# Layer 0 quantised feed-forward: gate and up one tile earlier, clips moved, a quarter of the last butterfly level moved to TensorE

**Profile.** One profiled execution on the slowest core, in us unless ns is written; L12 is line 12 of the kernel. 1 busy time (PEld: TensorE's weight loads), 2 busy tenths in 40 slices (PEclk: granted clock), 3 DMA queues, 4 the chain that ended last, 5 costly groups with the idle time before them and its releaser, 6 DMA issues. The chain is left out here.

```text
span 1580.3 us, 29321 instructions
## 1 busy us (share of the span) xinstructions
PE 1356.6 (86%) x7991; PEld 851.3 (54%) x7992; DVE 1048.1 (66%) x2409; ACT 793.6 (50%) x2354; POOL 633.8 (40%) x658
## 2 busy tenths in 40 slices
PE   6889996777689787999979999988995899969993
PEld 3555553455444353665455666564873666645662
DVE  5898986788569747223647888855344888863224
ACT  4667673576510045331108888822442888833330
POOL 3112420999577232771011111112545664214661
PEclk8999998899899789999989999967997999988997
DMA  5130001400100040896200000410552111412224
GB/s 185 49 113 23 19 12 63 155 0 0 37 17 0 9 157 11 250 296 202 67 26 23 27 22 22 168 52 27 146 143 77 52 50 33 173 55 64 83 83 167
DMA packets 96447, 124.80 MB, mean 79 GB/s; under 512 B 11117, under 2 KB 76464, under 8 KB 96112
## 3 DMA queue, kind: packets, MB, share of 16 engines
q1 hardware_dynamic: 85760, 95.80, 19.0%
q0 software_dynamic: 10608, 28.07, 6.2%
HBM read 91.31 MB, written 33.43 MB: 79 GB/s over the span
## 5 line engine op out<-in xcount | busy, mean ns | idle before, releaser
L717 ACT ACTIVATE l0a_prob<-l0a_ps_s,l0a_neg_max 128x128 f32<-128x128 f32 x512 | 137.6, 398 | 72.6 <-DVE l0a_neg_max L559 67.0
L717 ACT ACTIVATE l2a_prob<-l2a_ps_s,l2a_neg_max 128x128 f32<-128x128 f32 x512 | 138.4, 401 | 26.8 <-DVE l2a_neg_max L559 22.0
L1160 ACT ACTIVATE l3a_prob<-l3a_ps_s,l3a_neg_max 128x256 f32<-128x256 f32 x256 | 104.3, 481 | 33.5 <-DVE l3a_neg_max L1074 31.8
L219 POOL TENSOR_TENSOR ln_rstd<-ln_var_eps,minus_half 128x4 f32<-128x4 f32 (+1 forms) x14 | 23.1, 1656 | 240.4 <-POOLq L183 208.6
L559 DVE TENSOR_REDUCE l2a_neg_max<-l2a_ps_s 128x4 f32<-128x512 f32 x128 | 85.6, 683 | 19.4 <-PE l2a_ps_s L815 18.5
L502 POOL TENSOR_TENSOR l2a_k_head<-l2a_kT,head_of_row 128x512 f32<-128x512 f32 x32 | 33.1, 1053 | 157.8 <-DMA l2a_kT<-k_rows 157.8
L568 DVE COPY l0a_probT<-l0a_ps_t 128x512 f32<-128x512 f32 x128 | 84.5, 681 | 14.5 <-PE l0a_ps_t L827 14.4
L1074 DVE TENSOR_REDUCE l3a_neg_max<-l3a_ps_s 128x2 f32<-128x512 f32 x128 | 84.0, 679 | 12.9 <-PE l3a_ps_s L1211 12.0
L559 DVE TENSOR_REDUCE l0a_neg_max<-l0a_ps_s 128x4 f32<-128x512 f32 x128 | 85.3, 682 | 9.9 <-PE l0a_ps_s L815 9.1
L502 POOL TENSOR_TENSOR l0a_k_head<-l0a_kT,head_of_row 128x512 f32<-128x512 f32 x32 | 32.6, 1040 | 139.7 <-DMA l0a_kT<-k_rows 139.7
L1819 PE MATMUL l1a_ps_y<-l1a_kv,l1a_tap 128*128 128x512 f32 x192 | 84.1, 601 | 3.7 <-POOL l1a_kv L1791 3.7
(11 more groups left out here) (475 smaller groups left out, 3529.6 us busy)
## 6 DMA issues: line engine op xcount, KB each, us to landing
l1f_w_gu<-in_l1f_w_gu SPq DMA_DIRECT2D x32, 352.0 KB, 6.2
expert_results<-zeros SPq DMA_DIRECT2D x1, 8320.0 KB, 26.3
l1f_got<-expert_results SPq DMA_DIRECT2D x16, 512.0 KB, 4.4
expert_results<-l2f_y_sb SPq DMA_DIRECT2D x47, 128.0 KB, 1.7
l1f_w_d<-in_l1f_w_d SPq DMA_DIRECT2D x32, 176.0 KB
l2f_w_gu_all<-in_l2f_w_gu SPq DMA_DIRECT2D x1, 4096.0 KB, 13.9
l3f_w_gu_all<-in_l3f_w_gu SPq DMA_DIRECT2D x1, 4096.0 KB, 14.8
l3f_got<-expert_results SPq DMA_DIRECT2D x16, 256.0 KB, 5.1
```

The costliest lines, as they stand in the source:

```text
L717: last = act.activation(prob[4 * c + j][:, r * P:r * P + P], ps_s[j][:, r * P:r * P + P], ACT.Exp, bias=neg_max[:, j, r:r + 1])
L1160: last = act.activation(prob[4 * c + j][:, m * D:m * D + D], ps_s[j][:, m * D:m * D + D], ACT.Exp, bias=neg_max[:, j, m:m + 1])
```

**Timings so far.**

| what | value |
|---|---|
| median of 3 runs | 1571.68 us (1566.96 to 1581.73) |
| profiled execution: its time, its span | 1582.08 us, 1580.3 us |
| PE, DVE, ACT, POOL busy over the whole span | 86%, 66%, 50%, 40% |
| this stage, products of tiles 0 to 15 on DVE | 274.8 to 395.7 us (starts) |
| window 330 to 390 us: PE, DVE, ACT, POOL busy | 47.72, 50.86, 41.91, 57.87 of 60 us |
| granted TensorE clock in that window | 1.00 |
| DMA share in that window | 0.00 |

**Reference program.**

```python
def act_quant(x):                       # 8 bits, per token
    scale = 128 / clip(max(abs(x), axis=-1), 1e-5)
    return clip(round(x * scale), -128, 127) / scale
def bitlinear(x, w):   return einsum('bsh,oh->bso', act_quant(x), weight_quant(w))       # ternary weights
def h_bitlinear(x, w): return einsum('bsh,oh->bso', act_quant(fwht(x)), weight_quant(w)) # 1024-point Walsh-Hadamard
gate, up = bitlinear(x, w_gate), bitlinear(x, w_up)
return h_bitlinear(silu(gate) * up, w_down)
x = x + _L0_ffn_ref(_layernorm(x), w_gate, w_up, w_down)
```

**Patch.** Gate and up run three tiles ahead of the tile in hand instead of two; PE has gate between the two halves of `turn_mixed` and up behind the transform. x is clipped by ACT with a Relu (the sign and the offset are put back in the copy of the turned x) instead of by DVE. The rounded h stays in PSUM, and DVE's clip of it reads PSUM. ACT's rounding, clipping and normalising of later x tiles stand ahead of `round_h`, its copy of the turned x behind it. On POOL the last level covers six of eight 128-column blocks; the pair of blocks left is added and subtracted by PE, by accumulating two multiplications of 256 columns each with [H, H] and [H, -H].

```diff
 # POOL
+                even, odd = pairs(prod[u][:, 0:6 * P], P)
+                high, low = pairs(mixed[u][:, 0:6 * P], P)
+                pool.tensor_tensor(high, even, odd, ALU.add)
+                pool.tensor_tensor(low, even, odd, ALU.subtract).then_inc(mixed_done, 1)
...
 # DVE
-                dve.tensor_scalar(xq[:, :], xr[:, :], MAGIC, 127.0, ALU.subtract, ALU.min).then_inc(xq_done, 1)
...
-                dve.tensor_scalar(hq[:, :], rounded[:, :], MAGIC, 127.0, ALU.subtract, ALU.min).then_inc(hq_done, 1)
+                dve.tensor_scalar(hq[:, :], ps_f[:, :], MAGIC, 127.0, ALU.subtract, ALU.min).then_inc(hq_done, 1)
...
             def tile(t, u):
-                if ahead(t, 3):
-                    clip_x(t + 3)
                 if ahead(t, 2):
                     gate_times_up(t + 2, u)
-                scale_h(t, u)
                 if ahead(t, 4):
                     measure_x(t + 4, u)
+                scale_h(t, u)
...
 # ACT
+                act.activation(xq[:, :], xr[:, :], ACT.Relu, bias=clip_at[:, :], scale=-1.0).then_inc(xq_done, 1)
...
-                act.activation(xqT[u][:, :, :].rearrange("p c t -> p (c t)"), ps_xqT, ACT.Copy).then_inc(xqT_done, 1)
+                act.activation(xqT[u][:, :, :].rearrange("p c t -> p (c t)"), ps_xqT(t), ACT.Identity, bias=top_level[:, :],
+                               scale=-1.0).then_inc(xqT_done, 1)
...
-                if after(t, 1):
-                    act.wait_ge(hq_done, t)
-                act.activation(rounded[:, :], ps_f[:, :], ACT.Identity, bias=magic[:, :], scale=b_rec[:, :])\
+                act.activation(ps_f[:, :], ps_f[:, :], ACT.Identity, bias=magic[:, :], scale=b_rec[:, :])\
                     .then_inc(round_done, 1)
...
             def tile(t, u):
                 copy_mixedT(t, 0)
                 copy_mixedT(t, 1)
-                if ahead(t, 2):
-                    silu(t + 2, u)
+                if ahead(t, 3):
+                    silu(t + 3, 1 - u)
                 if after(t, 1):
                     copy_hqT(t - 1, 0)
+                if ahead(t, 4):
+                    round_x(t + 4, u)
+                if after(t, 1):
                     copy_hqT(t - 1, 1)
-                if ahead(t, 3):
-                    copy_xqT(t + 3, 1 - u)
+                if ahead(t, 4):
+                    clip_x(t + 4)
+                if ahead(t, 5):
+                    norm(t + 5, 1 - u)
                 round_h(t)
                 if ahead(t, 4):
-                    round_x(t + 4, u)
-                if ahead(t, 5):
-                    norm(t + 5, 1 - u)
+                    copy_xqT(t + 4, u)
...
 # PE
                     if after(t, 1):
-                        pe.wait_ge(round_done, t)
-                for c in range(half * NF // 2, (half + 1) * NF // 2):
-                    last = pe.matmul(ps_f[:, c * P:c * P + P], mixedT[:, c * P:c * P + P], had[:, :], start=True, stop=True)
+                        pe.wait_ge(hq_done, t)
+                for c in range(half * NF // 2, (half + 1) * NF // 2 - 2 * half):
+                    pe.matmul(ps_f[:, c * P:c * P + P], mixedT[:, c * P:c * P + P], had[:, 0, :], start=True, stop=True)
                 if half:
+                    for n in range(2):
+                        last = pe.matmul(ps_f[:, 6 * P:8 * P], mixedT[:, (6 + n) * P:(7 + n) * P],
+                                         had[:, n:n + 2, :].rearrange("p n c -> p (n c)"), start=(n == 0), stop=(n == 1))
                     last.then_inc(had_put, 1)
...
             def tile(t, u):
-                for half in range(2):
-                    turn_mixed(t, u, half)
-                    if ahead(t, 2):
-                        gate_up(t + 2, u, half)
+                turn_mixed(t, u, 0)
+                if ahead(t, 3):
+                    gate_up(t + 3, 1 - u, 0)
+                turn_mixed(t, u, 1)
                 for half in range(2):
                     transform(t, half)
                     if after(t, 1):
                         turn_hq(t - 1, half)
                 if ahead(t, 3):
-                    turn_xq(t + 3, 1 - u)
+                    gate_up(t + 3, 1 - u, 1)
+                if ahead(t, 4):
+                    turn_xq(t + 4, u)
                 if after(t, 1):
                     down(t - 1)
```

More of the change, by code:

```diff
@@ L143, in __init__ @@
         self.ffn_raw = [self.sb(f"ffn_raw{n}", [P, KC * FF], F32, self.early) for n in range(3)]
-        self.had = self.sb("had_matrix", [P, P], F32, self.early)
+        self.had = self.sb("had_matrix", [P, 3, P], F32, self.early)
         self.w_int = [self.sb(f"w_int{n}", [P, KC * FF], BF16, self.early) for n in range(3)]
@@ L321, in load_ahead @@
     elif b == 3:
-        sp.dma_start(core.had[:, :], core.dram["had"]).then_inc(core.had_in, 16)
+        sp.dma_start(core.had[:, 0:2, :], core.dram["had"].unsqueeze(1).broadcast_to([P, 2, P])).then_inc(core.had_in, 16)
         sp.dma_start(core.skip[:, :], core.dram["skip"].rearrange("(p a) -> p a", a=1)).then_inc(core.conv_in, 16)
@@ L1305, in hadamard_ffn @@
         had = core.had
-        magic = sb("magic", [P, 1])
+        magic, clip_at, top_level = (sb(n, [P, 1]) for n in ("magic", "clip_at", "top_level"))
         xn = [sb(f"xn{u}", [P, D]) for u in range(2)]
@@ L1311, in hadamard_ffn @@
         xqT = [sb(f"xqT{u}", [P, KC, P], BF16) for u in range(2)]
-        a_max, a_rec = [sb(f"a_max{u}", [P, 1]) for u in range(2)], sb("a_rec", [P, 1])
+        a_max, a_rec = ([sb(f"{n}{u}", [P, 1]) for u in range(2)] for n in ("a_max", "a_rec"))
         deq = [sb(f"deq{u}", [P, 2]) for u in range(2)]
@@ L1316, in hadamard_ffn @@
         gate = sb("gate", [P, FF])
-        prod = [sb(f"prod{u}", [P, FF]) for u in range(2)]
+        levels = [sb(f"levels{u}", [P, 2 * FF]) for u in range(2)]
+        prod, mixed = ([b[:, n * FF:n * FF + FF] for b in levels] for n in range(2))
         fly = sb("fly", [P, FF])
-        mixed = [sb(f"mixed{u}", [P, FF]) for u in range(2)]
         mixedT = sb("mixedT", [P, FF])
-        rounded = sb("rounded", [P, FF])
         hq = sb("hq", [P, FF], BF16)
@@ L1329, in hadamard_ffn, with ps_xqT @@
         ps_hqT = ps_q[:, 0:D].bitcast(BF16)
-        ps_xqT = ps_q[:, 0:P].bitcast(BF16)
+        first_xqT, later_xqT = (ps[:, 0:P].bitcast(BF16) for ps in (ps_q, ps_g))
+        def ps_xqT(t):
+            return first_xqT if isinstance(t, int) and t < 4 else later_xqT
         ps_y = ps_q[:, D:2 * D]
@@ L1339, in hadamard_ffn @@
             "rstd_done", "shift_done", "normed", "x_scaled", "x_rounded"))
-        zeroed = sem("zeroed")
+        zeroed, had_ready = sem("zeroed"), sem("had_ready")
         block = st.enter_context(nc.Block())
@@ L1352, in _ @@
             pool.memset(core.zeros[:, :], 0.0).then_inc(zeroed, 1)
-            pool.memset(magic[:, :], MAGIC).then_inc(const_done, 1)
+            for n, value in ((magic, MAGIC), (clip_at, MAGIC + 127.0), (top_level, 127.0)):
+                pool.memset(n[:, :], value).then_inc(const_done, 1)
             def butterflies(t, u):
@@ L1358, in butterflies, with pairs @@
                 if after(t, 2):
[L1359 to L1366, removed]
+                    pool.wait_ge(mixT_put, 2 * t - 2)
+                def pairs(m, width):
+                    v = m.rearrange("p (a two c) -> p a two c", two=2, c=width)
+                    return v[:, :, 0, :], v[:, :, 1, :]
+                even, odd = pairs(prod[u], W4)
+                high, low = pairs(fly[:, :], W4)
+                pool.tensor_tensor(high, even, odd, ALU.add)
+                pool.tensor_tensor(low, even, odd, ALU.subtract)
+                pool.drain()
+                even, odd = pairs(fly[:, :], 2 * P)
+                pool.tensor_tensor(pairs(prod[u], 2 * P)[0], even, odd, ALU.add)
+                pool.tensor_tensor(levels[u][:, :].rearrange("p (n c) -> p n c", c=2 * P)[:, 1:8:6, :], even, odd, ALU.subtract)
+                pool.drain()
+                even, odd = pairs(prod[u][:, 0:6 * P], P)
+                high, low = pairs(mixed[u][:, 0:6 * P], P)
+                pool.tensor_tensor(high, even, odd, ALU.add)
+                pool.tensor_tensor(low, even, odd, ALU.subtract).then_inc(mixed_done, 1)
             over_tiles(pool, butterflies)
@@ L1381, in measure_x @@
                 dve.drain()
[L1382 to L1387, removed]
-                if after(t, 1):
-                    dve.wait_ge(xqT_put, t)
-                dve.tensor_scalar(xq[:, :], xr[:, :], MAGIC, 127.0, ALU.subtract, ALU.min).then_inc(xq_done, 1)
+                if after(t, 2):
+                    dve.wait_ge(x_rounded, t - 1)
+                dve.reciprocal(a_rec[u][:, :], a_max[u][:, :]).then_inc(x_scaled, 1)
+                for n in range(2):
+                    dve.tensor_scalar(deq[u][:, n:n + 1], w_mean[:, n:n + 1], a_max[u][:, :], None, ALU.mult)\
+                       .then_inc(deq_done, 1)
             def gate_times_up(t, u):
@@ L1437, in _ @@
             measure_x(0, 0)
```

(61 more changed lines are left out.)

**Outcome.** Run time went up by 0.63%.

Over 20 runs the changed kernel takes 1585.76 us (median), the kernel before 1572.88 us over its own 20; the ratio, which leaves out two slow runs of the changed kernel (1602.87 and 1815.13 us), is 1.0063, 95% interval 1.0039 to 1.0088. It is slower by 0.63%, some 10 us.

What follows compares the result with a forecast made beforehand. The ring was to bind at about 8.4 us a tile (8.28 - 0.9 + 0.5 + 0.3 + 0.3), the middle staying within 1 or 2 us; start and drain gain 3 us, giving 1569 us, 8 in 10 between 1558 and 1578 us.

Steps and rivals of the forecast that it cites:

- a ring through PE, DVE and ACT: Steady tiles: second-half copy through transform, maximum, rounding and later x work to the next copy binds, about 8.4 us a tile.
- The terms of the prediction: Steady-tile ring: 8.28 - 0.9 + 0.5 + 0.3 + 0.3, written as about 8.4 us.
- POOL's work fell as forecast: POOL, each tile: last level shrinks by 2 x 0.32 us, slow operation falls from 1.69 to 1.27 us; about 7.1 us.
- 0.5 us for the wide multiplications: PE's transform in the ring: two 128-column float32 multiplications become 256 wide, costing about 0.5 us a tile.
- Rounding and normalising of x leaving (0.9 us): ACT's work on later x leaves the ring between rounding and first-half copy, saving 2.08 - 1.20 = 0.9 us.
- the copy of the turned x entering (0.3 us): ACT's copy of the turned x now stands between rounding and first-half copy, costing about 0.3 us.
- gate ahead of the turn (0.3 to 0.4 us): Before the second-half turn, gate's 1.03 us replaces the 0.58 us copy it ran beside, costing 0.3 to 0.4 us.
- the 1 to 2 us allowed: Middle of the stage, steady tiles: neither gains nor loses more than 1 or 2 us.
- PE waits for POOL at the start and in the drained end: Start and drained end: some four tiles gain 0.6 to 1.0 us each, 3 us in all.
- The strongest way to slower that was named: Ring: ACT's added clip and later x work fail to hide, 0.9 us returns; 9.3 us a tile, 1584 us.

**Why the prediction was wrong.**

It forecast a gain of some 3 us (1569 us, 1558 to 1578 us); the kernel became 0.63% slower (0.39 to 0.88%), a median of 1585.76 us against 1572.88 us. The stage, from its first rstd on POOL to the first rstd of the next sublayer, grew by 10.85 us, from 156.66 to 167.51 us.

The main cause of the loss is the quarter of the last butterfly level that went to PE. Its two multiplications of 256 columns take 0.42 us more a tile than the two of 128 that they replace, and they lie in the ring that sets the pace: second-half copy, transform, maximum, rounding, first-half copy, turn. Put alone into the kernel before, the quarter lengthened the stage from 156.66 to 163.35 us. With the level back on POOL in the changed kernel, the stage fell from 167.51 to 157.95 us, by 9.56 us, of which 4.14 us are two falls of PE's clock that went with it and 5.42 us are left for the longer tiles. The kernel fell from 1585.76 to 1569.0 us, by more than the stage; where the rest lies was not settled. The other 1.29 us of the stage's loss belong to the remainder of the change.

Step by step:

- That a ring through PE, DVE and ACT, not POOL, would bind once POOL is relieved: right. The terms of the prediction add up to 8.48 us a tile, where it wrote about 8.4; it measured 8.45 us, 8.28 us before. POOL's work fell as forecast (the subtraction slowed by DVE's clip from 1.69 to 1.27 us), and it then waited more than 1 us a tile.
- The terms of the ring: 0.5 us for the wide multiplications measured 0.42 us. Rounding and normalising of x leaving (0.9 us) and the copy of the turned x entering (0.3 us) measured 0.62 us together, and gate ahead of the turn (0.3 to 0.4 us) measured 0.42 us in the tile shown. The middle lost 1.57 us over nine tiles, within the 1 to 2 us allowed.
- That PE waits for POOL at the start and in the drained end (the last tiles, without x work), so that four tiles there gain 3 us: this step failed. Those stretches lost 9.28 us: 5.09 us up to tile 2 (2.49 us of it at the lower clock), 3.19 us from tile 11 to 15 (1.65 us of it at the lower clock) and 1.00 us behind it. In the kernel before, PE's turn waited for POOL only at tiles 0 and 1; in the drained end it waited for ACT's copy, and for POOL once, 0.15 us at the weight load of the last tile. Timeline of PE before:

```profile
284.00 1.11 PE L1566 MATMUL l0f_ps_t<-ident,l0f_mixed 128*128 128x128 f32 x4 [1.29 <-POOL l0f_mixed L1365]
...
292.01 0.66 PE L1566 MATMUL l0f_ps_t<-ident,l0f_mixed 128*128 128x128 f32 x4 [1.45 <-POOL l0f_mixed L1365]
...
400.66 0.66 PE L1566 MATMUL l0f_ps_t<-ident,l0f_mixed 128*128 128x128 f32 x4 [1.24 <-ACT l0f_mixedT L1483]
```

- At the start, the quarter alone in the kernel before cut those two waits to 0.76 and 0.48 us, and yet the second-half copy of tile 0 came 22.80 us after the first rstd, 22.79 us before. With the whole change there is no wait for POOL left: PE, in its program order, waits for the x of tile 3 and does gate and up of tile 2 before it turns tile 0. Timeline of PE after:

```profile
284.94 0.39 PE L1566 MATMUL l0f_ps_q<-identb,l0f_xq 128*128 128x128 bf16 x2 [3.43 <-ACT l0f_xq L1476]
...
288.15 0.60 PE L1588 MATMUL l0f_ps_t<-ident,l0f_levels 128*128 128x128 f32 x4
```

- In the drained end the wide multiplications still stand in the ring and nothing that leaves pays for them: a tile went from 7.30 to 7.73 us, to 7.72 us with the quarter alone, and back to 7.31 us with the level on POOL. Behind the last tile the clip of h, now read from PSUM, takes 1.23 us instead of 0.69 us; with the last wide multiplications that is the 1.00 us.
- The granted clock was not in the sum. In two profiled executions of the changed kernel it fell to 1.2 GHz in the same two tile intervals and cost 4.14 us in the first. With the level back on POOL, PE had the same 1.90 us of work in 4 us ahead of that place and the clock stayed at 2.4 GHz; with the quarter put into the kernel before it stayed there too. Between the copies of tiles 1 and 15 it fell only in kernels that had both the wide multiplications and the new order; between tiles 0 and 1 it also fell with the level on POOL, when the fill was put back. What makes it fall is not settled.
- What the deeper fill costs is open. With the fill of before put back, the second-half copy of tile 0 came 3.15 us earlier in the stage, but more of the stage ran at the lower clock and it took 167.50 us, unchanged. With the level on POOL as well, 3.29 us of head start became 0.33 us in the same way.
- The strongest way to slower that was named, ACT's later x work not hiding behind transform and maximum (9.3 us a tile), did not happen: that work ended ahead of the rounding.

What the rest of the change is worth: with everything of it but the quarter on PE, the steady tile is 8.03 us instead of 8.28 us, but the stage takes 157.95 us against 156.66 us. Its second-half copy of tile 0 comes 26.08 us after the first rstd instead of 22.79 us, and the end behind the last copy takes 13.86 us instead of 12.94 us. The ratio of the whole kernel to before is 0.9963 (0.9935 to 0.9991), so that gain is not in this stage. All ten of its runs lie between 1567.75 and 1572.21 us, while 12 of the 31 runs of before beside them took 1578.21 to 1588.14 us; why before has such runs was not tried.

**What to carry to other kernels.**

When an engine is busy almost without a pause and another ring has nearly the same period, work taken off the busy engine is worth nothing unless the ring shortens too, and work put into that ring costs its full length in every tile, the drained ones included. Sum the fill and the drain with the rows of those stretches, and ask there what each wait ends on: here the trace of before already showed PE waiting for ACT in the drain, not for POOL. Where two spans agree, compare the stage before believing it: here 10.85 us of loss in the stage were hidden by 13.8 us that the execution of before had lost elsewhere.

**What the runs showed of the hardware.**

POOL and DVE slow each other when DVE clips from SBUF to SBUF. Timeline of before: the clip of x (128x256) alone, the same clip beside POOL, and the clip of h (128x1024) alone:

```profile
269.16 0.29 DVE L1390 TENSOR_SCALAR l0f_xq<-l0f_xr 128x256 bf16<-128x256 f32 x1 [1.33 <-ACT l0f_xr L1463]
...
328.87 1.35 DVE L1390 TENSOR_SCALAR l0f_xq<-l0f_xr 128x256 bf16<-128x256 f32 x1
...
414.76 0.69 DVE L1414 TENSOR_SCALAR l0f_hq<-l0f_rounded 128x1024 bf16<-128x1024 f32 x1
```

Timeline of after, the clip of h from PSUM at the same place, with POOL at rest:

```profile
425.14 1.23 DVE L1425 TENSOR_SCALAR l0f_hq<-l0f_ps_f 128x1024 bf16<-128x1024 f32 x1
```

Beside POOL the clip of x took 1.35 us instead of 0.29 us, and POOL's operation 1.69 us instead of 1.27 us; from PSUM the clip of h takes 1.21 to 1.23 us in all 16 tiles, with or without POOL beside it. With the quarter alone moved and DVE's clips left as they were, the slow operation on POOL was another one: one of the two of the last level took 1263 ns, the other 1046 ns, against 996 and 998 ns in the changed kernel. The Trainium skill, "GPSIMD Engine Reference", Key points, has POOL share its SBUF interfaces with DVE and contend with DVE's two-port modes; the trace agrees that the two slow each other, with the 1.69 and 1.27 us above; in which mode DVE ran it does not show. The Trainium skill, "VectorE: DVE Perf Modes", Why PSUM operands drop a tier, lets a float32 operand in PSUM run at the plain rate only; the trace agrees, 1.23 us against 0.69 us for the same 1024 columns. Moving a clip to PSUM to spare POOL is paid on DVE, and here POOL did not need the sparing.

The lower clock came in the same tiles in two executions of the changed kernel, behind a stretch (1.90 and 1.91 of 4 us busy) after which the changed kernel with the last butterfly level back on POOL kept the higher one: equal busy time just ahead did not tell which.
